# A decoder layer on one core: the loop over head groups written as straight code, and V's low part placed earlier in the first pass

### Which function is being tuned?

```python
# x: 32 x 64 tokens of 512; 32 query heads in 8 groups, head size 128, float32
q, k, v = x @ Wq, x @ Wk, x @ Wv            # q: 4 heads a group, k and v: 1 a group
q, k = rope(q), rope(k)
probs = softmax(causal(q @ k.T * 128 ** -0.5))
x = layernorm(x + (probs @ v) @ Wo + bo)
x = layernorm(x + cross_attention(x, ctx))  # 8 heads, along the other axis
x = layernorm(x + routed_sign_ffn(x))
```

### Which lines change?

The helper that runs the passes no longer opens a hardware loop: the groups 0 to 7 are written out on TensorE, ScalarE, VectorE and GpSimd, and the load loop is written out on SyncE. The values that waits compare with are then constants everywhere. In pass 0 alone `values_low` stands ahead of `shift`, the first part of the softmax; in all other passes it stays where it was, after the first `add` and the third `mixed_low`.

```diff
-        def over_groups(eng, iteration, finish):
-            for c in range(CHUNKS):
-                iteration(c, 0, c, c == 0, False)
-            with eng.Fori(1, G - 1) as g:
+        def over_groups(iteration, finish):
+            for g in range(G):
                 for c in range(CHUNKS):
-                    iteration(g * CHUNKS + c, g, c, False, False)
-            for c in range(CHUNKS):
-                iteration(ALL - CHUNKS + c, G - 1, c, False, True)
+                    iteration(g * CHUNKS + c, g, c, g == 0 and c == 0, g == G - 1)
             finish(ALL)
...
-            with sp.Fori(2, G) as g:
+            for g in range(2, G):
                 load_wqkv(g)
                 load_wo(g)
...
-            over_groups(pe, iteration, finish)
+            over_groups(iteration, finish)
...
+                if first:
+                    values_low(n, first)
                 shift(n)
                 if not first:
                     if first_group:
                         dve.wait_ge(biased, n * PAIRS)
                     add(m, mc, 0)
                     mixed_low(m, 2)
-                values_low(n, first)
+                    values_low(n, first)
```

More of the change, by code:

```diff
@@ L390, in attention_a @@
             def attention_a(m):
-                if not isinstance(m, int) or m >= 1:
+                if m >= 1:
                     pe.wait_ge(o_low_done, 4 * m)
@@ L653, in swap @@
                 act.wait_ge(projected, PROJ_TILES * n + j + 1)
-                if not isinstance(n, int) or ROPE_TILES * n + j >= 2:
+                if ROPE_TILES * n + j >= 2:
                     act.wait_ge(rotated, ROPE_TILES * n + j - 1)
@@ L678, in mixed_high @@
                 act.wait_ge(mixed, 4 * m + r + 1)
-                if r >= 2 or not isinstance(m, int) or m >= 1:
+                if r >= 2 or m >= 1:
                     act.wait_ge(out_projected, 4 * m + r - 1)
@@ L799, in finish @@
                 mixed_high(m, 3)
-            over_groups(act, iteration, finish)
+            over_groups(iteration, finish)
             for s in range(1, STEPS):
@@ L947, in stats_landed @@
                 dve.wait_ge(norm_step[k], 2 * t + 1)
-                if not isinstance(t, int) or t >= 1:
+                if t >= 1:
                     dve.wait_ge(rstd_done[k], t)
@@ L1070, in iteration @@
                 m, mc = n - 1, (c - 1) % CHUNKS
-                first_group = isinstance(g, int) and g == 0
+                first_group = g == 0
                 last_chunk = last_group and c == CHUNKS - 1
@@ L1142, in finish @@
                 dve.wait_ge(routing_zeroed, 1)
-            over_groups(dve, iteration, finish)
+            over_groups(iteration, finish)
             for s in range(1, STEPS):
@@ L1225, in iteration @@
                     split_wo_low(g)
-                if isinstance(g, int) and g == 0:
+                if g == 0:
                     add_bias(c)
-            over_groups(pool, iteration, lambda n: None)
+            over_groups(iteration, lambda n: None)
             pool.wait_ge(projected, ALL * PROJ_TILES)
```

### Where does the old version spend its time?

How to read it: one execution, slowest core, us unless ns; L and a number is a source line. 1 busy time by engine, 2 the same in 40 slices (tenths; PEclk the granted TensorE clock), 3 DMA queues, 4 the chain that set the end, 5 groups by cost and what they waited for, 6 DMA issues and landing times.

```text
span 1304.8 us, 25965 instructions
## 1 busy us (share of the span) xinstructions
PE 1221.5 (94%) x9952; PEld 1018.8 (78%) x9952; DVE 836.5 (64%) x1397; ACT 566.3 (43%) x994; POOL 661.8 (51%) x626
## 2 busy tenths in 40 slices
PE   7799999989998999999998999899999999788875
PEld 6688888878887888878887888688888887666664
DVE  6557665656566655746574657566666558889983
ACT  4444444424443444444443444244444445355552
POOL 5855844344435353635364543444364433367774
PEclk9899999989999999989999999899999999889996
DMA  6100110010000010001000100000000002011110
GB/s 223 51 2 1 37 49 1 1 34 14 36 1 34 1 49 1 8 27 49 1 1 34 49 1 1 34 30 20 1 33 1 1 1 69 26 35 60 51 40 35
DMA packets 12927, 37.26 MB, mean 29 GB/s; under 512 B 2784, under 2 KB 3424, under 8 KB 10896
## 3 DMA queue, kind: packets, MB, share of 16 engines
q1 hardware_dynamic: 12816, 35.61, 7.9%
HBM read 31.41 MB, written 4.19 MB: 27 GB/s over the span
## 4 chain that ended last, share of the span: by engine, by line
PE 60%; issue 16%; POOL 12%; DVE 9%; ACT 2%; DMA 0%; POOLq 0%; SPq 0%; DVEq 0%; ACTq 0%
PE ps L337 10%; PE ps L338 10%; PE ps L339 10%; PE ps L371 7%; PE ps L373 6%; PE ps L372 6%; PE ps L385 4%; POOL swapped L1196 4%; POOL q_rot L1204 3%; POOL wo_low L1189 2%; PE ps L348 1%; PE ps L361 1%; PE ps L362 1%; DVE stats L942 1%; ACT pt L642 1%
## 5 line engine op out<-in xcount | busy, mean ns | idle before, releaser
L1196 POOL TENSOR_TENSOR swapped<-swapped,const 128x512 f32<-128x512 f32 x160 | 206.5, 1291 | 376.4 <-ACT swapped L642 373.3
L642 ACT ACTIVATE swapped<-ps 64x512 f32<-64x512 f32 x320 | 189.8, 593 | 431.4 <-PE ps L339 400.7
L337 PE MATMUL ps<-x_high,w_high 128*128 128x512 f32 x768 | 308.3, 401 | 12.7 <-DVE v_low L832 5.9
L338 PE MATMUL ps<-x_low,w_high 128*128 128x512 f32 x768 | 305.2, 397 | 15.2 <-issue 15.2
L873 DVE TENSOR_TENSOR by_cos<-ps,const 128x512 f32<-128x512 f32 x160 | 110.7, 692 | 305.3 <-ACT swapped L642 255.2
L339 PE MATMUL ps<-x_high,w_low 128*128 128x512 f32 x768 | 305.2, 397 | 0.0
L371 PE MATMUL ps<-wo_high,o_high 128*128 128x512 f32 x512 | 204.0, 398 | 0.9
L373 PE MATMUL ps<-wo_high,o_low 128*128 128x512 f32 x512 | 199.5, 390 | 0.0
L372 PE MATMUL ps<-wo_low,o_high 128*128 128x512 f32 x512 | 199.4, 389 | 0.0
L339 PEld LDWEIGHTS ps<-x_high,w_low 128*128 128x128 f32 x768 | 147.8, 192 | 47.4 <-issue 16.2
L337 PEld LDWEIGHTS ps<-x_high,w_high 128*128 128x128 f32 x768 | 148.1, 193 | 45.5 <-issue 7.5
(11 more groups left out here) (106 smaller groups left out, 1778.5 us busy)
## 6 DMA issues: line engine op xcount, KB each, us to landing
stage<-in_wqkv SPq DMA_DIRECT2D x7, 1536.0 KB, 6.6
stage<-in_wo SPq DMA_DIRECT2D x8, 1024.0 KB, 4.8
ctx_t<-in_ctx SPq DMA_DIRECT2D x16, 256.0 KB, 2.8
out<-final SPq DMA_DIRECT2D x16, 256.0 KB, 2.1
resid<-in_x SPq DMA_DIRECT2D x3, 1024.0 KB, 12.8
stage<-in_wqkv SPq DMA_DIRECT2D x1, 1280.0 KB, 8.7
resid<-in_x SPq DMA_DIRECT2D x4, 256.0 KB, 4.2
raw_w<-in_f_w SPq DMA_DIRECT2D x1, 1024.0 KB
```

The lines of the kernel that those rows point to most:

```text
L337: mm(acc, w_high[:, k, cols], x_high[:, k, tok], start=(k == 0), stop=False)
L338: mm(acc, w_high[:, k, cols], x_low[:, k, tok], start=False, stop=False)
L642: return nc.scalar.activation(dst, src, ACT.Copy)
L1196: gp.tensor_tensor(part, part, sin.unsqueeze(1).to_broadcast([P, 8, T]), ALU.mult)\
```

### What were the times without the change?

| | before |
|---|---|
| time, median of 3 runs | 1306.45 us |
| profiled execution: its own time | 1306.59 us |
| its span | 1304.8 us |
| TensorE busy (matmuls) | 1221.5 us, 94% |
| VectorE busy | 836.5 us, 64% |
| GpSimd busy | 661.8 us, 51% |
| ScalarE busy | 566.3 us, 43% |
| instructions in the span | 25965 |
| mean granted TensorE clock | 0.97 |
| instruction queues q8 and q14 | 1.49 MB and 0.16 MB |
| chain that ended last | PE 60%, issue 16%, POOL 12%, DVE 9%, ACT 2% |

### Faster or slower?

New time over old: 0.9736, so faster.

The changed kernel takes 1272.08 us, the median of 4 runs (1270.75 to 1273.21), against 1306.51 us before, also of 4 runs: a ratio of 0.9736 with a 95% interval of 0.9719 to 0.9753. The profiled execution took 1270.75 us by its own time, and its span is 1269.0 us.

A forecast was written before the change was run, and what follows sets the result against it. The prediction took TensorE to bound the attention stage: 1306.45 - 36.0 (five back edges) - 1.5 (V's low part) = 1268.9 us, a little off for the loop's entry and exit, so 1268.5 us, range 1263 to 1274.

The forecast's parts named there:

- The bound: Attention stage: TensorE bounds it, the four chunks of a group following each other with its matmuls almost back to back.
- The size of the loop part: Five back edges of the loop over groups 1 to 6: straight code saves 5 x (73.25 - 66.05) = 36.0 us.
- Pause and clock: After each jump: TensorE's waits of 1.26 and 2.73 us and the half-clock matmuls behind them should both go.
- No new pauses: Groups 1 to 6: straight code adds no gaps; otherwise 24 gaps cost 173 us, about 1440 us; slower had chance 0.02.
- V's low part: First pass: V's low operations end 4.7 us earlier, but the third projection waits for its bank; 1.5 us saved.
- Entry and exit of the loop: At the loop's entry and exit a little comes off, taking 1268.9 to 1268.5 us.

### Why was the prediction right?

The kernel went from 1306.51 to 1272.08 us because TensorE no longer jumps back at the end of a head group. Each of its five jumps had cost 6.5 to 7.6 us: two pauses and a stretch at the lower clock behind them. The forecast was 1268.5 us, with a range of 1263 to 1274; cause and place were right, and the measured time lies 3.6 us above the forecast.

- **The bound.** The forecast took TensorE's stream as what bounds the stage. With that stream alone written out, and all the others left in their loops, the kernel took 1273.21 us against 1306.97: the whole gain. With TensorE alone left in its loop it took 1303.96 us, nearly all of the loss. So the jumps of the other engines and the load loop were not what held TensorE.
- **The size of the loop part.** The forecast was five times the difference between a boundary with a jump (73.25 us) and one without (66.05 us), 36.0 us. In the traces the stretch from the scoring matmuls of pass 1 to those of pass 31, the last, went from 1020.12 to 984.50 us, 35.6 us. The straight boundary took 65.87 us. The forecast had read the first and the fifth jump; the second and the fourth were cheaper (72.5 and 72.4 us), so the five boundaries gave 35.3 us. With two groups written out in each round, so two jumps instead of five, the kernel took 1286.34 us against 1305.83. At the boundaries without a jump the waits still compared with registers and cost 0.2 us each, so the cost goes with the number of jumps.
- **Pause and clock.** The forecast counted the slow matmuls behind the pauses to the same cause. It put five matmuls between the two pauses; in every trace with jumps there are four, which changes no term of the sum. At the first jump the trace has 4.0 us of pauses and 14 matmuls 0.43 us apart instead of 0.23, 2.7 us more; in the changed kernel both are gone, and the granted clock of the stretch is 1.00 instead of 0.95. At the second and fourth jump only 8 matmuls were slow, which is why these were cheaper.
- **No new pauses.** The forecast held that straight code keeps up with TensorE, from groups 0 and 7. It did: over 24 more passes there is no pause marked "issue" in a projection. The loop had not saved TensorE any fetching either. With TensorE's stream alone written out the instruction queue q8 moved 79 packets instead of 91 and q14 the same 20; with the other engines' streams alone written out q8 moved the same 91 and q14 34 instead of 20. So q8 carries TensorE's code, and TensorE read each round anew: 44 packets from 300 to 1000 us with the loop, 36 without. The other engines' loops were not read anew: q14 moved nothing in those 700 us. The Trainium skill, "Runtime: NRT & Kernel Launch", section "Instruction fetch mechanics", says that an engine's instruction memory is refilled block by block, purely in sequence, with no instruction cache that would profit from locality; the numbers of q8 agree, and those of q14 show that the other engines' short rounds needed no refill. The same section of the Trainium skill says that the cost of going on to the next block is mostly hidden; the straight groups agree. That a jump exposes a fetch fits the traces: q8 moved 91 packets with five jumps, 85 with two and 79 or 80 with none, and in each of the 17 second pauses of the four kernels in which TensorE jumps, one q8 packet arrived. That TensorE waited for that packet is likely, not shown: the kernels here do not part the fetch from the jump.
- **V's low part, the step that was too large.** The forecast gave it 1.5 us: the wait for V 4.7 us shorter, and most of it paid back when VectorE comes late to the first projection. The mechanism came as forecast: 5.85 us became 1.12 us, a new pause of 4.27 us came in front of the third projection, and the clock fell behind it. The size did not. The third projection started at 50.67 instead of 52.43 us, 1.8 us earlier (2.4 us counted from the scoring of pass 0) where 2.6 us were forecast, and the lower clock took back 1.6 us of that. What was left was 0.2 us up to the scoring of pass 1, or 0.8 us counted from the scoring of pass 0 (29.87 against 29.06 us). Alone in the old loop this change gave 29.90 us in that stretch and a time ratio of 0.9999 (0.9989 to 1.0009), so no gain that can be measured.
- **Entry and exit of the loop.** The forecast took 0.4 us off for them. It was a guess without a row of its own, and no stretch of the trace shows it apart from the 35.6 us.
- **Where the 3.6 us are.** Between the profiled executions the span fell by 35.8 us, where 37.9 us were forecast: 0.8 us are missing in the loop part with its entry and exit, and 1.3 us in V's. The rest is spread. The profiled execution took 1270.75 us, the fastest of the four; the median is 1.3 us above it. The four executions differ more from one another (2.5 us) than the four of the kernel before beside them (0.4 us), though on another chip 19 executions of that one spread over 6.5 us (1303.50 to 1309.98). Two stretches differ with the same code. The scoring of pass 0 came at 35.66 to 37.74 us in the seven profiles. The stage behind the last scoring took 217.97 us, but 220.15 us in a run with all loops written out and V left in place, 2.2 us more, at a granted clock of 0.61 instead of 0.66 in its last stretch. That the other runs of the changed kernel lost their 1.3 us there is likely and not shown.

Open is why the kernel in which only TensorE loops was 3.0 us faster than the kernel before (ratio 0.9977, 0.9963 to 0.9990). Its pauses add up to the same 20.6 us, while 50 matmuls ran at the lower clock behind its jumps instead of 57; what sets that number is not shown.

### What carries over to other kernels?

A hardware loop on the engine that bounds the kernel can cost at every jump back, here about 7 us on TensorE, and the cost is read by comparing one stretch of equal work with and without a jump, at more than one jump, as they differ; write that engine's stream out, or put more work in a round, and leave the others in their loops if code size matters. Look behind each pause for matmuls at the lower clock and count them to the pause. When a wait is shortened by moving work ahead on a busy in-order engine, follow what was moved back to the next buffer that it frees: here 4.7 us saved at one wait came back as 4.27 us at another, with the lower clock behind it.

### What did the runs show of the hardware?

- After a jump TensorE paused twice: 0.6 to 1.3 us at the jump and, behind four matmuls, 2.7 to 3.8 us, in all 17 jumps that the traces show. Behind that, 7 to 14 matmuls ran at the lower clock. The two pauses together stayed near 4.1 us per jump (20.6 to 20.7 us over five), whether or not the other engines jumped too; with two jumps left it was 4.5 us each.
- TensorE's loop read its code anew each round: 44 packets of queue q8 from 300 to 1000 us, 36 without the loop. The other engines' loops read nothing in that time (no packet of q14); written out they read 16 packets, and with two groups in a round q14 moved 46 packets in all instead of 20.
- TensorE held a granted clock of 1.00 over the 984.50 us between the scores of the passes 1 and 31 of the changed kernel, with hardly a pause; nothing there took it down.
- The start and the second stage, where TensorE works in short bursts, are where executions of the same code differ: the scoring of pass 0 came at 35.66 to 37.74 us, and the second stage took 217.96 to 220.93 us over the seven profiled runs, with the last 45 to 48 us at a granted clock between 0.61 and 0.70.
